# Layer 0 of a two-layer graph network, spread over the tiles of two earlier batches

## The diff under test

Rows 7 to 17 of batch b+1 now stand beside tiles 1 to 7, the path of batch b+1 beside tiles 8 to 13 (source rows and hidden nodes still behind tile 15), and rows 1 to 6 of batch b+2 beside tiles 10 to 15; the opening makes rows 1 to 6 of batch 1. The pair sums and the gating of batch b+2 (rows 0 to 7) move with them, to tiles 7 to 15 and the end. So that two batches can be under way, `x_norm` and `edge` get two buffers, and the layer norm of batch b+3 is made in step b. The scratch pieces of `left` move to the ends of its three parts. The variance and the columns are copied out of PSUM by ScalarE instead of VectorE; the 1e-5 is added on GpSimd; `w_scale` is applied in the copy of the degree row instead of in the diagonal of the constants; the last operand of the columns' product covers source and destination together, 8 matmuls instead of 16.

```diff
+EARLY_ROWS = 6
+FREE_AT = [LEFT_AT[n] + blocks * P - ROW for n, blocks in enumerate(LEFT_MAX)]
+ACTIV_T, LEAKY_T, SQ_T = FREE_AT
+DROW_T, LN_SQ, LONE_T = LEAKY_T, LEAKY_T, SQ_T
...
+CHAIN = {"hidden": 2, "var": 1, "columns": 1, "source": 4, "nodes": 2}
+EARLY_ORDER = ["hidden", "var", 1, 2, "columns", 3, 4, 5, 6, "source", "nodes"]
+FIRST_ORDER = ["hidden", "var", 1, 2, "columns", "source", "nodes", 3, 4, 5, 6]
...
-ROWS_AT = {1: [1, 2], 2: [3, 4], 3: [5, 6], 4: [7, 8], 5: [9], 6: [10, 11], 7: [12], 8: [13],
-           9: [14, 15], 10: [16], 11: [17]}
-SUMS_AHEAD_AT = {10: [0], 11: [1], 12: [2, 3], 13: [4], 14: [5, 6], 15: [7, 8]}
-SUMS_AHEAD_END = [9, 10]
+ROWS_AT = {1: [7, 8], 2: [9], 3: [10, 11], 4: [12], 5: [13, 14], 6: [15], 7: [16, 17]}
+NEXT_AT = {10: [1, 2], 11: [3], 12: [4], 13: [5], 15: [6]}
+GATE_NEXT_AT = {8: [0], 9: [1], 10: [2], 11: [3], 12: [4], 14: [5]}
+GATE_NEXT_END = [6, 7]
+SUMS_NEXT_AT = {7: [0], 8: [1, 2], 9: [3, 4], 10: [5, 6], 11: [7, 8], 12: [9, 10], 13: [11], 14: [12, 13], 15: [14]}
+SUMS_NEXT_END = [15]
...
-J_RESID, J_CENTER, J_HIDDEN, J_SRC, J_NEXT = 12, 13, 14, 15, 14
+J_RESID, J_CENTER, J_HIDDEN, J_COLUMNS, J_STD, J_EDGE, J_NEXT = 8, 9, 10, 11, 11, 13, 13
...
+        def rows_of(b, j):
+            return ([(b + 1, r) for r in ROWS_AT.get(j, []) if b + 1 < BATCH]
+                    + [(b + 2, r) for r in NEXT_AT.get(j, []) if b + 2 < BATCH])
...
 # VectorE, end of a step
                 if l0:
-                    edges(b + 1)
                     shifts(b + 1, 0)
-                if more:
-                    make_k(b + 2, [0])
                 finish(b)
                 if l0:
                     hidden_out(b + 1)
                 if more:
-                    variance(b + 2)
-                    make_k(b + 2, [1])
+                    for r in GATE_NEXT_END:
+                        gate_row(b + 2, r)
+                if b + 3 < BATCH:
+                    variance(b + 3)
...
 # ScalarE
             def left_row(b, r, turns):
-                base = work_base(b) + TURN_AT[r]
-                if r == 1:
-                    act.wait_ge(s_drained, base)
-                if r == 3 and b > 1:
+                base = WORK_AT[b, r]
+                if r == EARLY_ROWS + 1:
+                    if b > 0:
+                        act.wait_ge(s_drained, base)
+                    if b < BATCH - 1:
+                        act.wait_ge(s_vsum, b + 2)
+                if r == EARLY_ROWS + 2 and b > 1:
                     act.wait_ge(s_lsm, b - 1)
...
+                if l0:
+                    src_out(b + 1, (0, 1))
                 weigh(b, TILES - 2)
                 if l0:
-                    src_out(b + 1, range(4))
+                    src_out(b + 1, (2, 3))
                 exponentials(b, TILES - 1)
                 weigh(b, TILES - 1)
                 if l0:
                     steepen(b + 1, 0)
-                if more:
-                    square(b + 2)
...
 # GpSimd
-                if more:
-                    center(b + 2)
-                    sum_unit(b + 2, SUMS_AHEAD_END[0])
-                    normalize(b + 2)
-                    sum_unit(b + 2, SUMS_AHEAD_END[1])
+                    if j == J_NEXT + 1 and b + 3 < BATCH:
+                        center(b + 3)
+                lone(b)
+                if more:
+                    for n in SUMS_NEXT_END:
+                        sum_unit(b + 2, n)
+                if b + 3 < BATCH:
+                    normalize(b + 3)
```

More of the change, by code:

```diff
@@ L57 @@
 LEFT_ROW = LEFT_AT[-1]
-LONE_T, ACTIV_T, SQ_T, LEAKY_T, LN_SQ = 0, ROW, 2 * ROW, 3 * ROW, 4 * ROW
-DROW_T = LEFT_AT[1]
-assert LN_SQ + ROW <= LEFT_ROW
+EARLY_ROWS = 6
+FREE_AT = [LEFT_AT[n] + blocks * P - ROW for n, blocks in enumerate(LEFT_MAX)]
+assert all(LEFT_AT[r % LEFTS] + r * P <= FREE_AT[r % LEFTS] for r in range(EARLY_ROWS + 1))
+ACTIV_T, LEAKY_T, SQ_T = FREE_AT
+DROW_T, LN_SQ, LONE_T = LEAKY_T, LEAKY_T, SQ_T
 TURNS = [-(-r // 4) for r in range(TILES)]
@@ L97, with work_turns @@
-C_COLS = C_VAR + 2
-def work_base(b):
-    return W_GATES + W_STEP * b
+CHAIN = {"hidden": 2, "var": 1, "columns": 1, "source": 4, "nodes": 2}
+EARLY_ORDER = ["hidden", "var", 1, 2, "columns", 3, 4, 5, 6, "source", "nodes"]
+FIRST_ORDER = ["hidden", "var", 1, 2, "columns", "source", "nodes", 3, 4, 5, 6]
+def work_turns():
+    at, k = {}, W_GATES
+    for n in range(BATCH + 1):
+        for e in (FIRST_ORDER if n == 1 else EARLY_ORDER) + [*range(EARLY_ROWS + 1, TILES), "degrees"]:
+            b = n - 1 if e in CHAIN else n
+            if 0 <= b < BATCH:
+                at[b, e] = k
+                k += CHAIN.get(e, 2) if isinstance(e, str) else TURNS[e]
+    return at
@@ new lines, with turned_by @@
+WORK_AT = work_turns()
+assert all(WORK_AT[b, e] % 2 == 0 for b in range(BATCH) for e in ("hidden", "degrees"))
+def turned_by(b, r):
+    return WORK_AT[b, r] + TURNS[r]
+ROWS_AT = {1: [7, 8], 2: [9], 3: [10, 11], 4: [12], 5: [13, 14], 6: [15], 7: [16, 17]}
+NEXT_AT = {10: [1, 2], 11: [3], 12: [4], 13: [5], 15: [6]}
+GATE_NEXT_AT = {8: [0], 9: [1], 10: [2], 11: [3], 12: [4], 14: [5]}
+GATE_NEXT_END = [6, 7]
+SUM_IN = {r: UNITS_OF[r + 1] for r in range(UNIT - 1, TILES - 1)}
+SUMS_NEXT_AT = {7: [0], 8: [1, 2], 9: [3, 4], 10: [5, 6], 11: [7, 8], 12: [9, 10], 13: [11], 14: [12, 13], 15: [14]}
@@ L118, in gnn_program @@
         src_row = sb("src_row", NODES)
-        x_norm = sb("x_norm", ROW)
+        x_norms = [sb(f"x_norm{i}", ROW) for i in range(2)]
         x1 = [sb("x1", ROW)[:, :], src_row[:, ROW:NODES]]
@@ L131, in gnn_program @@
         low_b = sb("low_b", TILES)
-        minus_half = sb("minus_half", TILES)
+        minus_half = sb("minus_half", 1)
         std_inv = sb("std_inv", TILES)
-        src_col = sb("src_col", TILES)
-        dst = sb("dst", TILES)
         flag = sb("flag", TILES)
-        edge = sb("edge", TILES)
+        edges_of = [sb(f"edge{i}", TILES) for i in range(2)]
+        cols = sb("cols", 2 * TILES)
+        src_col, dst = cols[:, 0:TILES], cols[:, TILES:2 * TILES]
         shift = sb("shift", TILES)
         total_sum = sb("total_sum", TILES)
-        total_inv = sb("total_inv", TILES)
-        lone_sum = sb("lone_sum", CH)
+        total_inv = total_sum
+        lone_sum = left[:, LONE_T:LONE_T + CH]
         uniform = sb("uniform", 1)
@@ L154, in gnn_program @@
         s_adjt = [sem(f"adjt_loaded{i}") for i in range(ADJT_SLOTS)]
-        s_x = sem("x_loaded")
+        s_x = [sem(f"x_loaded{i}") for i in range(2)]
         s_stored = sem("out_stored")
@@ L301, in _ @@
             load_xt(1)
-            load_x(1)
-            load_pairs_behind(1, range(len(UNITS_OF[0]), AHEAD), False)
+            load_pairs_behind(1, range(len(UNITS_OF[0]), 6), False)
+            load_x(2)
+            load_pairs_behind(1, range(6, AHEAD), False)
             for b in range(BATCH - 2):
@@ L340, in invert_degree @@
                 pool.wait_ge(s_degc, TILES * b + r + 1)
-                nc.gpsimd.tensor_tensor(deg_inv[:, r:r + 1], deg[:, r:r + 1], minus_half[:, r:r + 1],
+                if r == 0 and b > 0:
+                    pool.wait_ge(s_filled, WORK_AT[b - 1, "degrees"] + 2)
+                nc.gpsimd.tensor_tensor(deg_inv[:, r:r + 1], deg[:, r:r + 1], minus_half[:, :],
                                         ALU.pow).then_inc(s_deg, 1)
@@ L412, in _ @@
             invert_std(0)
[L413 to L418, removed]
+            row(1, 2, UNITS_OF[2])
+            for r in range(3, EARLY_ROWS + 1):
+                row(1, r, UNITS_OF[r])
+                if r == 4:
+                    center(2)
+            normalize(2)
+            sum_row(1, EARLY_ROWS + 1)
             for b in range(BATCH - 2):
@@ L450, in degree, with gate_row @@
                 nc.vector.tensor_scalar(deg[:, r:r + 1], deg[:, r:r + 1], 1e-12, None, ALU.max).then_inc(s_degc, 1)
[L452 to L455, removed]
+            def gate_row(b, r):
+                for n in UNITS_OF[r]:
+                    k_unit(b, n)
             def mean(n):
-                dve.wait_ge(s_x, 16 * (n + 1))
-                nc.vector.tensor_reduce(ln_mean[:, :], tch(x_norm[:, :]), AX_X, ALU.add).then_inc(s_lsum, 1)
+                dve.wait_ge(s_x[n % 2], 16 * (n // 2 + 1))
+                nc.vector.tensor_reduce(ln_mean[:, :], tch(x_norms[n % 2][:, :]), AX_X, ALU.add).then_inc(s_lsum, 1)
                 dve.wait_ge(s_lsum, n + 1)
@@ L516, in logits @@
                 if j == 0:
-                    dve.wait_ge(s_drained, work_base(b) + W_SRC + 4)
+                    dve.wait_ge(s_drained, WORK_AT[b, "source"] + 4)
                 dve.sem_inc(s_begun, 1)
@@ L560, in step @@
                 for j in range(1, TILES):
-                    rows = ROWS_AT.get(j, []) if l0 else []
-                    ended = [r - 2 for r in rows]
+                    rows = rows_of(b, j)
                     if j >= 2:
                         invert(b, j - 2)
-                    if rows and ended[0] >= 0:
```

(144 more changed lines are left out.)

136 lines of the change are left out of this document (69 added, 67 removed).

## What the kernel has to compute

```python
def layer0(x, W, U, w_scale):
    Ws = 0.5 * (W + swapaxes(W, -1, -2))
    K = Ws * sigmoid(U @ U.T)[None]
    d = rsqrt(maximum(K.sum(-1), 1e-12))
    return w_scale * einsum('bnm,bmc->bnc', K * d[:, :, None] * d[:, None, :], x)

def layer1(inp, adj, W, a):
    h = inp @ W
    lh = leaky_relu(h, 0.2)
    e = (lh @ a[:64, 0])[:, :, None] + (lh @ a[64:, 0])[:, None, :]
    dj = 0.8 * adj + 0.2 * e
    att = softmax(where(dj > 0, dj, -1e12), axis=1)
    return relu(einsum('bij,bjo->bio', att, h))

x = x + layer0(maximum(layernorm(x), 0), adj, U, w_scale)
x = x + layer1(maximum(layernorm(x), 0), adj, W, a)
```

## Baseline

| what | value |
|---|---|
| time, median of 3 runs | 1151.69 us (1146.95 to 1153.85) |
| the profiled execution: its time, its span | 1147.48 us, 1145.7 us |
| TensorE matmul busy | 904.7 us (79%), mean granted clock 0.868 |
| ScalarE busy | 797.9 us (70%) |
| VectorE busy | 737.8 us (64%) |
| GpSimd busy | 640.5 us (56%) |
| chain that ended last | PE 34%, ACT 23%, DVE 16%, issue 12%, POOL 9%, DMA 5% |
| HBM | 253 GB/s over the span |

### Its profile

The page is one execution under the profiler, slowest core; times in us unless marked ns, Lnnn a source line. Parts: engine busy times, 40 slices in busy tenths (PEclk is TensorE's granted clock), DMA queues, the critical chain, the costliest instruction groups (busy, mean ns, idle before and its releaser), DMA issues.

```text
span 1145.7 us, 13926 instructions
## 1 busy us (share of the span) xinstructions
PE 904.7 (79%) x4432; PEld 442.1 (39%) x4432; DVE 737.8 (64%) x1666; ACT 797.9 (70%) x1330; POOL 640.5 (56%) x397
## 2 busy tenths in 40 slices
PE   7798589884997859984998848979599867988556
PEld 3344534351443524442443614435144433445111
DVE  3732596639857397558866398663985568762663
ACT  5344369963899349973799438994499736995796
POOL 5974875557645586557755675465764567512001
PEclk9899689987998779977899679997799777997887
DMA  6866868775878767785687757886577856643563
GB/s 232 282 207 247 299 229 287 297 302 188 305 279 321 277 219 265 262 336 214 250 318 288 283 184 287 295 318 256 216 268 265 317 237 239 235 168 126 203 227 122
DMA packets 49786, 290.72 MB, mean 254 GB/s; under 512 B 5536, under 2 KB 7584, under 8 KB 23072
## 3 DMA queue, kind: packets, MB, share of 16 engines
q1 hardware_dynamic: 49712, 289.83, 68.5%
HBM read 285.61 MB, written 4.19 MB: 253 GB/s over the span
## 4 chain that ended last, share of the span: by engine, by line
PE 34%; ACT 23%; DVE 16%; issue 12%; POOL 9%; DMA 5%; ACTq 0%; DVEq 0%; SPq 0%; POOLq 0%
PE acc L916 12%; ACT left L646 7%; PE acc L822 7%; ACT adjt L709 7%; ACT adjt L717 6%; DVE k_rows L436 6%; POOL k_rows L332 5%; PE work L886 4%; DMA adjt<-adj_t 4%; DVE adjt L520 3%; PE work L896 3%; PE work L800 3%; POOL deg_inv L341 2%; PE work L874 2%; DVE adjt L522 1%
## 5 line engine op out<-in xcount | busy, mean ns | idle before, releaser
L332 POOL TENSOR_TENSOR k_rows<-pair 128x1024 f32<-128x1024 f32 (+1 forms) x192 | 372.1, 1945 | 86.6 <-DMA pair<-adj_pairs 66.2
L916 PE MATMUL acc<-adjt,weighed 128*64 128x512 f32 x1024 | 285.7, 683 | 64.7 <-ACT weighed L727 63.3
L709 ACT ACTIVATE adjt<-adjt,edge 128x2048 f32<-128x2048 f32 x128 | 256.2, 2002 | 20.1 <-DVE low_b L522 13.6
L341 POOL TENSOR_TENSOR deg_inv<-deg,minus_half 128x1 f32<-128x1 f32 x128 | 151.6, 1184 | 206.1 <-DVE deg L450 205.3
L436 DVE CUSTOM_DVE_ANT_0 k_rows<-k_rows,gate 128x1024 f32<-128x1024 f32 (+1 forms) x192 | 233.6, 1253 | 44.4 <-POOL k_rows L332 44.4
L717 ACT ACTIVATE adjt<-adjt,shift 128x2048 f32<-128x2048 f32 x128 | 256.1, 2001 | 0.1
L520 DVE CUSTOM_DVE_ANT_0 adjt<-adjt,src_row 128x1024 f32<-128x1024 f32 x128 | 190.8, 1491 | 90.0 <-ACT exps L699 61.6
L822 PE MATMUL acc<-k_rows,scaled 128*64 128x512 f32 (+3 forms) x640 | 190.0, 604 | 59.1 <-ACT scaled L656 59.1
L800 PE MATMUL work<-cst,k_rows 128*128 128x128 f32 x960 | 150.3, 290 | 45.4 <-DVE deg_part L436 25.8
L646 ACT ACTIVATE left<-work 128x512 f32<-128x512 f32 (+3 forms) x288 | 149.0, 527 | 48.9 <-PE work L800 32.1
L800 PEld LDWEIGHTS work<-cst,k_rows 128*128 128x128 f32 x960 | 106.0, 145 | 184.1 <-issue 121.8
(11 more groups left out here) (70 smaller groups left out, 801.0 us busy)
## 6 DMA issues: line engine op xcount, KB each, us to landing
adjt<-adj_t SPq DMA_DIRECT2D x128, 1024.0 KB, 5.7
pair<-adj_pairs SPq DMA_DIRECT2D x80, 1024.0 KB, 6.2
pair<-adj_pairs SPq DMA_DIRECT2D x16, 896.0 KB, 5.1
pair<-adj_pairs SPq DMA_DIRECT2D x16, 768.0 KB, 5.9
pair<-adj_pairs SPq DMA_DIRECT2D x16, 640.0 KB, 4.1
pair<-adj_pairs SPq DMA_DIRECT2D x16, 512.0 KB, 4.0
pair<-adj_pairs SPq DMA_DIRECT2D x16, 384.0 KB, 5.2
x_norm<-x_rows SPq DMA_DIRECT2D x8, 512.0 KB, 10.9
```

Of the source, the lines that this page charges most:

```text
L332: nc.gpsimd.tensor_tensor(k_rows[:, at:at + w], p[:, 0:w], p[:, w:2 * w], ALU.add).then_inc(s_sum, 1)
L341: nc.gpsimd.tensor_tensor(deg_inv[:, r:r + 1], deg[:, r:r + 1], minus_half[:, r:r + 1], ALU.pow).then_inc(s_deg, 1)
L709: nc.scalar.activation(a, a, ACT.Prelu, bias=edge[:, j:j + 1], scale=-1.0, alpha=STEEP).then_inc(s_steep, 1)
L916: m = pe.matmul(chunk_of(acc1, q), weighed[j % 2][:, :], adjt[j % ADJT_SLOTS][:, q * CHUNK:(q + 1) * CHUNK], start=(j == 0), stop=False)
```

## Timing with the edit

Slower: a run takes 2.6% more time than it did.

| | before | after |
|---|---|---|
| time, median of 4 runs | 1150.29 us (1146.95 to 1153.85) | 1179.21 us (1177.68 to 1182.73) |
| profiled span | 1145.7 us | 1177.0 us |
| TensorE busy, mean granted clock | 904.7 us, 0.868 | 885.3 us, 0.884 |
| VectorE busy | 737.8 us | 752.8 us |
| ScalarE busy | 797.9 us | 800.7 us |

The changed kernel is slower: after over before is 1.0255, 95% interval 1.0215 to 1.0296. VectorE's busy time grew by 15.0 us, ScalarE's by 2.8; TensorE and GpSimd were busy for less time.

What follows compares the result with a forecast made beforehand. No engine fills a step; ScalarE's 19.0 us of idle time between batches is the loss. Six steps save 84 us, step seven about 25, the opening adds about 15: 1151.7 - 84 - 10 = 1058 us, range 1020 to 1110.

Steps and rivals of the forecast that it cites:

- step seven: Next-to-last step, with no early rows of a later batch beside it: about 25 us less.
- 14 us less in each steady step: Change of batch: ScalarE's waits for source rows, edges and first inverted degree nearly go, 84 us over six steps.
- the late tiles light: Tiles 10 to 15 of a step: lighter, so rows 1 to 6 of the batch after next can fill them.
- 5 us of the seam stay: Change of batch: finish, hidden, gating of rows 6 and 7 and variance precede the next logits; 5 of 19.0 us remain.
- The opening takes 15 us more: Start of the kernel: taking on six rows of batch 1 adds about 15 us.
- The way to the slower side: Tiles 7 to 15: pair loads gather, in-order engines stop at row 7's waits; 3 us more a step, 1175 us; slower 0.08.
- DMA share of 0.80 at 119.6 us a step: Steady step: the DMA share would rise from 0.74 to about 0.80, still leaving room.

## Looking back

### Why the prediction was wrong

The prediction was 1058 us, 92 us faster; the kernel took 1179.21 us, 28.9 us slower. It summed three terms: 14 us saved at the seam (the tiles around the change of batch: 15, 0, 1, 2) of each of six steady steps, 25 us saved in step seven, which has no batch after next beside it, and 15 us added in the opening.

**Main cause.** The opening that builds the lead of six rows costs 45.3 us up to the first batch's end (its finish), step seven returns 21.4 us of it, and the five steps between the first and the sixth finish, which were to pay for it, took 678.9 us against 670.2: the waits that left the seam came back in tiles 8 to 14 of the same step. Of the 31.4 us between the traces, opening and step seven make 23.9, the five full steps 8.7, and the last step -1.2. The terms added up to 94 us saved; 79 of the 125 us between that and the traces are in the five full steps, which were to save 70 us and lost 8.7.

**"14 us less in each steady step": the step that failed.** The prediction took the idle time at the seam as time off the step. It did shrink, by nearly what was forecast: around the seam ScalarE idled 33.0 us in one steady step before and 20.2 us after. But in tiles 8 to 14 it idled 2.7 us before and 17.7 us after, and that step stayed at 136.6 us. The prediction had called the late tiles light and never counted what VectorE would do in them. Tiles 8 to 14 now hold the path (the serial steps behind layer 0: residual, hidden rows, variance, columns, edges) and, of the batch after next, pair sums, up to two gatings a tile and the first rows. The residual, the edges and the gatings stand in VectorE's one queue: in one step VectorE is busy 49.9 of their 57.2 us, against 27.9 of 45.7 before. In tile 8 the totals that release ScalarE's next work stand behind the residual and two gatings; this line of ScalarE's timeline in the kernel after shows the wait:

```profile
654.38 0.35 ACT L781 ACTIVATE weighed<-hidden,total_sum 128x64 f32<-128x64 f32 x1 [3.19 <-DVE total_sum L575]
```

With the gating of the early rows cut to 128 columns, the rest of it left out, the step was 8.3 us shorter, 4.8 us of it in these tiles. So VectorE's queue is shown to make 4.8 of their 11.5 us. ScalarE's waits in these tiles of the kernel after (us in total, times, longest) name the candidates for the rest:

```profile
ACT weighed L781 <- DVE total_sum L575: 6.7, 5, 3.1
ACT scaled L694 <- POOL deg_inv L361: 3.1, 2, 1.6
ACT std_inv L736 <- PE work L947: 2.6, 1, 2.6
ACT left L715 <- PE work L919: 1.8, 1, 1.8
ACT cols L742 <- PE work L960: 1.7, 1, 1.7
ACT left L684 <- PE work L870: 1.6, 1, 1.6
```

Three of them (variance, degree row, columns: 6.1 us) are the path's own serial hand-overs, which no longer stand at the seam but stop the same in-order ScalarE in mid-step. Step seven of the same kernel has the path in these tiles too, but nothing of any later batch. There they took 37.7 us, and ScalarE idled 4.4 us:

```profile
ACT std_inv L736 <- PE work L947: 2.1, 1, 2.1
ACT left L715 <- PE work L919: 1.8, 1, 1.8
ACT adjt L763 <- DVE low_b L544: 0.5, 1, 0.5
```

So the path's hand-overs alone make about 4 us of the 17.7; the other 13 appear only with the work of later batches beside it. Cutting the gating took 4.5 us of ScalarE's idle time away and left a longer wait for inverted degrees, 5.4 us instead of 3.1. How the rest divides between the early rows, their pair sums and the layer norm begun there stays open. That the early rows stand among the path's steps is not it: with them up to two tiles later the kernel took 1184.6 us.

Some of VectorE's share is stretch. In that step the gatings of these tiles took 10.6 us more than the shortest times of their sizes, most of them beside a pair sum of GpSimd (lines in the last section). No run took the stretch away alone.

**"5 us of the seam stay": too small.** One wait there, ScalarE's for the inverted degree of row 5 that stands ahead of row 7, is 14.28 us. The prediction had listed finish, hidden rows, gates and the layer-norm variance in front of it, and left out what GpSimd does behind the variance. VectorE and GpSimd at that seam of the kernel after:

```profile
718.86 1.23 DVE L532 SCALAR_TENSOR_TENSOR src_row<-acc,src_row 128x1024 f32<-128x1024 f32 x1 [4.22 <-PE acc L999]
...
725.29 0.18 DVE L495 TENSOR_SCALAR ln_var<-ln_var 128x16 f32<-128x16 f32 x1
725.38 0.15 DVE L476 TENSOR_REDUCE deg<-deg_part 128x1 f32<-128x4 f32 x1
```
```profile
725.55 2.92 POOL L379 TENSOR_TENSOR ln_var<-ln_var,minus_half 128x16 f32<-128x16 f32 x1 [16.66 <-DVE ln_var L495]
728.55 1.90 POOL L382 TENSOR_TENSOR x_norm<-x_norm,ln_var 128x1024 f32<-128x1024 f32 x1
730.41 0.54 POOL L361 TENSOR_TENSOR deg_inv<-deg,minus_half 128x1 f32<-128x1 f32 x1
```

VectorE idles 4.22 us before the finish, GpSimd 16.66 us before the norm, and then the norm of a later batch runs ahead of the degree that ScalarE waits for. With the variance moved ahead of the finish into VectorE's idle time, and nothing else changed, the five full steps were 5.4 us shorter each and the kernel took 1153.71 us, 0.75% above the kernel before. The kernel before had a layer norm at its seam too, so this chain is a gain that the change left lying, not a cost that it added.

**"The opening takes 15 us more": 45.3 us.** The prediction gave six rows 2.5 us each. 6.2 us are lost ahead of batch 0's residual, which starts at 111.0 instead of 104.8 us; why is not shown. The path of batch 0, with two of the rows among its steps, takes 7.3 us more up to the first logits. Then the gap to the second logits is 40.0 us instead of 7.5: a row came every 5.7 to 7.8 us, and the last after 14.75 us, behind the norm of batch 2. From there to the first finish the two kernels take the same time within 1 us, so the first steady step saved nothing either. With the pair sums one row earlier the first finish came 7.5 us sooner and the kernel took 1169.45 us. With rows 4 to 6 beside tiles of batch 0 that already hold other rows, the first finish came 6.2 us sooner and the kernel took 1172.4 us, so hiding those rows there does not bring back their price either.

**What held.** Step seven is 21.4 us shorter (25 forecast). Pair loads did not become the limit: GpSimd waited 48.2 us for them, 66.2 before. The way to the slower side that the prediction named was 1175 us, by pair loads that gather and in-order engines that stop, each step 3 us longer. Its time is near the measured one by luck: the loads were waited for less, each full step grew by 1.7 us, and the opening, which it did not name, made most of the loss. Its DMA share of 0.80 at 119.6 us a step comes out at 0.83 from its own numbers; nothing hung on it.

### What to carry to other kernels

Idle time that is moved out of a seam is only gained if the stretch that receives the work has room on every engine it queues on: count the receiving stretch engine by engine, here VectorE at 27.9 of 45.7 us before and 49.9 of 57.2 after, and not only the engine that idles at the seam. Its busy times can also grow there by stretch: 12 gatings took 23.1 us instead of 12.5 beside the pair sums. A deeper lead between batches is paid for once at the start, here 45.3 us against 21.4 returned near the end, and the steps between have to earn the rest back. Behind a long wait, look for work in program order that is not needed yet: moving one reduction ahead of the finish was worth 5.4 us a step.

### What the runs showed of the hardware

A VectorE gating that starts while a pair sum runs on GpSimd ends about one gating's time after that sum. GpSimd and VectorE in tile 8 of the kernel after:

```profile
649.75 2.09 POOL L350 TENSOR_TENSOR k_rows<-pair 128x896 f32<-128x896 f32 x1 [1.22 <-DMA pair<-adj_pairs]
```
```profile
650.03 2.89 DVE L465 CUSTOM_DVE_ANT_0 k_rows<-k_rows,gate 128x1024 f32<-128x1024 f32 x1
...
652.85 1.21 DVE L465 CUSTOM_DVE_ANT_0 k_rows<-k_rows,gate 128x1024 f32<-128x1024 f32 x1
```

The first gating takes 2.89 us and ends 1.08 us after the sum; the second, with no sum beside it, takes 1.21 us. Three more that started while such a sum ran, in tiles 8 and 9 of two steps, took 3.11, 2.77 and 3.35 us, and each ended 1.08 us after its sum. The Trainium skill, page "SBUF — State Buffer", section "SBUF: two separate sides", says that the memory port pair which VectorE and GpSimd share is an exclusive lock held for a whole instruction, for VectorE operations with two SBUF inputs beside a GpSimd operation that reads SBUF; these lines agree, with 2.89 against 1.21 us. Over the whole run the stretch is hardly more than before: of the 1,024-column gatings that the timelines list between 300 and 980 us, 15 of 51 were stretched past 1.3 us before and 17 of 50 after. But the change moved it. In the kernel before none of the gatings in tiles 8 to 14 was stretched; in the kernel after 5 to 7 of 12 are, for 6.9 to 10.6 us a step, and the gating above stands in front of the totals that ScalarE waits 3.19 us for. How much of the step's time that makes, no run shows.
